# First attention of layer 1 through TensorE turns, waits on stored blocks, and values and half the keys computed in layer 0

## The edit

- Layer 0 begins on TensorE after three weight transfers instead of five; the two transfers of `wz` have a semaphore of their own that is waited for before the loop. The columns and the bias are loaded from ScalarE's queue, and ScalarE runs one small Exp first.
- In layer 0's last two batches TensorE also computes layer 1's `values(0, 0)`, one chunk at a time between other work, and after its last product the context part of keys 0 and 1. Layer 1 begins with the context part of keys 2 and 3, then turns the first latents, computes queries, and the latent part of the keys.
- For batch 0 VectorE handles the halves one after the other (maxima, normalise). Half 0 is turned by VectorE and DMA as before; half 1 is turned by TensorE (16 transposes in the four score banks) and copied by ScalarE. `attend(0)` waits for these copies for its second half.
- In all batches VectorE's turn of a half waits, block by block, until the half before has been stored to DRAM, and no longer until it has been read back.

```diff
 def layer0(nc, a, PS, sem, C, cols, rows, rows1, ident, hsum, halfs, s_const, s_ident, bn, load_x1, load_ctx1, l0_out,
-   weights1, s_w1):
+   weights1, s_w1, ctxT, s_ctx):
     stats, mv, bnt, s_bnv = bn
...
 s_w0 = sem("l0_weights_loaded")
+s_wz = sem("l0_output_weights_loaded")
 s_in = sem("l0_inputs_loaded")
...
         load(0)
-        sp.dma_start(cols[:, :], a["cols"]).then_inc(s_const, 16)
         for n in range(2):
-            sp.dma_start(bias2[n * HALF:(n + 1) * HALF, :], a["cols"][0:CI, 0:2]).then_inc(s_const, 16)
-            sp.dma_start(wz[n * HALF:(n + 1) * HALF, :], a["wz"][0:CI, :]).then_inc(s_w0, 16)
+            sp.dma_start(wz[n * HALF:(n + 1) * HALF, :], a["wz"][0:CI, :]).then_inc(s_wz, 16)
         sp.dma_start(hsum[:, :], a["hsum"]).then_inc(s_hsum, 16)
...
         TP, G, F, T, U, O = (ring(k) for k in ("tp", "g", "f", "t", "u", "o"))
-        pe.wait_ge(s_w0, 80)
+        pe.wait_ge(s_w0, 48)
         pe.wait_ge(s_ident, 3)
...
+        def first_values(c):
+
+            nc.tensor.matmul(PS[5][:, :], ctxT[:, c, 0:P], weights1[2][:, c, :], start=(c == 0), stop=(c == NC - 1))
+
+        def first_keys():
+
+            for m in range(2):
+                for c in range(NC):
+                    nc.tensor.matmul(PS[6][:, m * 256:m * 256 + P], weights1[1][:, c, m * P:(m + 1) * P], ctxT[:, c, 0:P],
+                                     start=(c == 0), stop=(c == NC - 1))
+
...
         g_proj(1)
+        pe.wait_ge(s_wz, 32)
         with pe.Fori(1, B - 1) as i:
...
         turn_probs(B - 2, (2, 3))
+        pe.wait_ge(s_w1, 16 * 12)
+        pe.wait_ge(s_ctx, 16)
+        pe.wait_ge(TP.free, TP.read(B - 1, 2))
+        first_values(0)
         out_y(B - 2)
...
         turn_probs(B - 1, (0, 1))
+        first_values(1)
         turn_probs(B - 1, (2, 3))
+        first_values(2)
         out_y(B - 1)
+        first_values(3)
         out_z(B - 1)
+        pe.wait_ge(G.free, G.read(B - 1, 1))
+        first_keys()
...
         TP, G, F, U, O = (ring(k) for k in ("tp", "g", "f", "u", "o"))
+        act.dma_start(cols[:, :], a["cols"]).then_inc(s_const, 16)
+        for n in range(2):
+            act.dma_start(bias2[n * HALF:(n + 1) * HALF, :], a["cols"][0:CI, 0:2]).then_inc(s_const, 16)
+        act.wait_ge(s_ident, 3)
+        nc.scalar.activation(y[:, 0:H2], halfs[:, :], ACT.Exp)
         act.wait_ge(s_const, 48)
...
 s_hold1 = sem("l1_score_wait_held")
+s_lat0 = sem("l1_first_latents_turned")
+s_hT0 = sem("l1_first_latents_copied")
+s_turn0 = sem("l1_first_probs_turned")
+s_copy0 = sem("l1_first_probs_copied")
...
 S = {k: (sem(f"l1_{k}_psum_ready"), sem(f"l1_{k}_psum_free")) for k in rings}
-FRONT = {5: ["v0", "q", "v1"], 6: ["k0", "next_latents"], 7: ["latents", "k1"]}
+FRONT = {5: ["v0", "q", "v1"], 6: ["k0", "next_latents"], 7: ["k1"]}
 LOOP = {5: ["q", "v0", "h0", "h3"], 6: ["k0", "tn", "h1", "out"], 7: ["k1", "v1", "h2", "next_latents"]}
...
-    if isinstance(i, int) and i == 0:
-        return slot(0, "latents")
     return slot(i - 1, "next_latents")
...
                 sp.sem_inc(s_hold, 1)
-                sp.wait_ge(s_probsT, MOVES * 2 * i)
+                sp.wait_ge(s_probsT, MOVES * (2 * i - 1))
                 sp.sem_inc(s_hold, 1)
-            for half in range(2):
+            for half in range(1 if isinstance(i, int) and i == 0 else 2):
                 heads = slice(HH * half, HH * half + HH)
-                n = 2 * i + half
+                n = 2 * i + half - (0 if isinstance(i, int) and i == 0 else 1)
                 for m in range(NB):
...
+        def first_latents():
+
+            pe.wait_ge(s_lat, 1)
+            for c in range(NC):
+                mm = nc.tensor.transpose(PS[0][:, c * P:(c + 1) * P], lat[:, c * P:(c + 1) * P], ident[:, :])
+            mm.then_inc(s_lat0, 1)
+
+        def context_keys():
+
+            ps = claim(slot(0, "k1"))
+            for e in range(2):
+                m = 2 + e
+                for c in range(NC):
+                    nc.tensor.matmul(ps[:, e * 256:e * 256 + P], k_w[:, c, m * P:(m + 1) * P], hT[:, c, 0:P],
+                                     start=(c == 0), stop=(c == NC - 1))
+
+        def latent_keys(half):
+
+            u = slot(0, f"k{half}")
+            for e in range(2):
+                m = 2 * half + e
+                for c in range(NC):
+                    mm = nc.tensor.matmul(PS[u.bank][:, e * 256 + P:(e + 1) * 256], k_w[:, c, m * P:(m + 1) * P], hT[:, c, P:2 * P],
+                                          start=(c == 0), stop=(c == NC - 1))
+            mm.then_inc(u.ready, 1)
+
+        def first_turns():
+
+            pe.wait_ge(SR.free, SR.read(0, NG))
+            for k in range(4):
+                pe.wait_ge(s_norm, HH // 2 + k + 1)
+                pe.sem_inc(s_hold1, 1)
+                for e in range(2):
+                    for n in range(NK):
+                        mm = nc.tensor.transpose(PS[k][:, (2 * e + n) * P:(2 * e + n + 1) * P], probs[:, HH + 2 * k + e, n * P:(n + 1) * P],
+                                                 ident[:, :])
+                mm.then_inc(s_turn0, 1)
+
...
             ps = claim(u)
-            copied(latents_slot(i))
+            if isinstance(i, int) and i == 0:
+                pe.wait_ge(s_hT0, 1)
+            else:
+                copied(latents_slot(i))
             for m in range(NC):
...
             pe.wait_ge(O.free, O.count)
+            first = isinstance(i, int) and i == 0
             for half in range(2):
-                pe.wait_ge(s_probsT, MOVES * (2 * i + half + 1))
+                if first and half:
+                    pe.wait_ge(s_copy0, 4)
+                else:
+                    pe.wait_ge(s_probsT, MOVES * (2 * i + half + 1 - (0 if first else 1)))
                 pe.sem_inc(s_hold1, 1)
...
                 keys(i, 1)
+                first_turns()
             attend(i - 1)
...
-        values(0, 0)
-        turn_latents(0)
+        pe.wait_ge(A[5].free, 1)
+        pe.sem_inc(slot(0, "v0").ready, 1)
+        claim(slot(0, "k0"))
+        context_keys()
+        first_latents()
         queries(0)
-        keys(0, 0)
-        keys(0, 1)
+        latent_keys(0)
+        latent_keys(1)
         scores(0, 0)
...
-        def batch(i, last=False):
+        def batch(i, first=False, last=False):
             copy_q(i)
             copy_k(i, 0)
+            if first:
+                copy_k(i, 1)
+                for k in range(4):
+                    first_copy(k)
             squares(i - 1)
-            copy_k(i, 1)
+            if not first:
+                copy_k(i, 1)
             for n in range(NK):
...
+        def first_copy(k):
+
+            act.wait_ge(s_turn0, k + 1)
+            for e in range(2):
+                h = HH + 2 * k + e
+                ac = nc.scalar.activation(probsT[:, :, :, h, :], PS[k][:, 2 * e * P:(2 * e + 2) * P]
+                                          .rearrange("p (n a i) -> p n a i", n=NK, i=D1), ACT.Copy)
+            ac.then_inc(s_copy0, 1)
+
         batch_norm(0, True)
+        act.wait_ge(s_lat0, 1)
+        nc.scalar.activation(hT[:, :, P:2 * P], PS[0][:, :].rearrange("p (c t) -> p c t", c=NC), ACT.Copy).then_inc(s_hT0, 1)
         copy_v(0, 0)
-        copy_latents(0)
         copy_q(0)
...
             exps(0, g)
-        with act.Fori(1, B - 1) as i:
+        batch(1, first=True)
+        with act.Fori(2, B - 1) as i:
             batch(i)
...
-            n = 2 * i + half
-            if not isinstance(n, int) or n > 0:
-                dve.wait_ge(s_probsT, MOVES * n)
-            dve.wait_ge(s_norm, HH // 2 * (n + 1))
+            n = 2 * i + half - (0 if isinstance(i, int) and i == 0 else 1)
+            dve.wait_ge(s_norm, HH // 2 * (2 * i + half + 1))
             dve.sem_inc(s_hold, 1)
...
             for m in range(NB):
+                if not isinstance(n, int) or n > 0:
+                    dve.wait_ge(s_blocks[m], 16 * n)
+                    dve.sem_inc(s_hold, 1)
                 nc.vector.transpose(turned[:, :, m, :, :], blocks[:, :, m, :, :]).then_inc(s_turned, 1)
...
         SR.begin(0)
-        for g in range(NG):
-            maxima(0, g)
-        probabilities(0)
+        for half in range(2):
+            for g in range(4):
+                maxima(0, 4 * half + g)
+            normalise(0, half)
+            if half == 0:
+                turn_probs(0, 0)
         with dve.Fori(1, B) as i:
...
 layer0(nc, a, PS, sem, C, cols, rows, rows1, ident, hsum, halfs, s_const, s_ident, bn, load_x1, load_ctx1,
-       l0_out, (q_w, k_w, v_w, out_w, mlp_w1, mlp_w2), s_w1)
+       l0_out, (q_w, k_w, v_w, out_w, mlp_w1, mlp_w2), s_w1, hT, s_ctx)
 layer1(nc, a, PS, sem, C, R, CS, ident, halfs, bn_scale, bn_shift, bn, (wyin, xin1, maski, hT), load_x1, load_ctx1,
...
```

## The computation

```python
# layer 0 (C = 128, CI = 64)
g_x = einsum('oc,bct->bto', Wg, x_this) + bg
theta = einsum('oc,bct->bot', Wtheta, x_this) + btheta
phi = einsum('oc,bct->bot', Wphi, x_other) + bphi
f_div_C = softmax(einsum('bci,bcj->bij', phi, theta))
y = einsum('bij,bjo->bio', f_div_C, g_x)
w_y = einsum('oc,btc->bot', Wz, y) + bz
w_y = gamma * (w_y - mean(w_y, (0, 2))) * rsqrt(var(w_y, (0, 2)) + EPS) + beta   # over all batches
latents = w_y + x_this
# layer 1 (16 heads of 32; x is the context)
h = concatenate([x, latents], axis=1)                 # 128 context rows, 128 latent rows
q = latents @ q_w + q_b
k, v = h @ kv_w + kv_b
attn = softmax(where(mask, einsum('bkhd,bnhd->bhkn', q, k) / DH, -inf))
attn_out = einsum('bhkn,bnhd->bkhd', attn, v) @ out_w + out_b + latents
out = gelu(rmsnorm(attn_out) @ mlp_w1 + mlp_b1) @ mlp_w2 + mlp_b2 + latents
# layers 2 (recurrent mixing) and 3 (grouped attention) follow
...
```

## Where the time went without the edit

| | |
|---|---|
| median of 3 runs | 2186.82 us (2186.16 to 2188.26) |
| the profiled execution's own time | 2186.22 us |
| its span in the trace | 2184.4 us |
| busy in the span | TensorE 2101.8 us (96%), VectorE 1178.7 (54%), ScalarE 1098.7 (50%), GpSimd 556.8 (25%) |
| layer 0, layer 1, layers 2 and 3 | about 0 to 186 us, 186 to 1080 us, the rest |
| TensorE busy and granted clock, 183.3 to 206 us | 16.69 of 22.70 us, 0.85 |
| the same, 206 to 250 us | 27.75 of 44.00 us, 0.77 |
| the same, 304 to 358 us (one batch of the loop of layer 1) | 54.00 of 54.00 us, 1.00 |
| issue of the first context tile, of the last `wz` | 2.74 us, 5.57 us |

### Profiler output for the unedited kernel

One profiled execution on the slowest core, in us unless ns is written; L12 is line 12 of the kernel. 1 busy time (PEld: TensorE's weight loads), 2 busy tenths in 40 slices (PEclk: granted clock), 3 DMA queues, 4 the chain that ended last, 5 costly groups with the idle time before them and its releaser, 6 DMA issues. The chain is left out here.

```text
span 2184.4 us, 56007 instructions
## 1 busy us (share of the span) xinstructions
PE 2101.8 (96%) x21728; PEld 1519.2 (70%) x21728; DVE 1178.7 (54%) x3275; ACT 1098.7 (50%) x3372; POOL 556.8 (25%) x573
## 2 busy tenths in 40 slices
PE   8997799999999999999899999999999999999987
PEld 3445577777777777777577787777777787778764
DVE  4774333333333333333355676666766666777655
ACT  4554344444444444444233566555556555556634
POOL 0001000000000000000144444444344444344430
PEclk9999899999999999999989999999999999999999
DMA  4541333333333333333450222222221222222121
GB/s 164 182 145 50 103 100 100 99 99 99 98 99 99 98 98 98 99 99 88 134 152 17 52 53 52 52 61 62 64 51 50 51 57 62 67 54 53 48 60 36
DMA packets 211422, 180.57 MB, mean 83 GB/s; under 512 B 92960, under 2 KB 171168, under 8 KB 208928
## 3 DMA queue, kind: packets, MB, share of 16 engines
q1 hardware_dynamic: 202080, 152.74, 27.3%
q0 software_dynamic: 2240, 12.58, 1.7%
q10 hardware_dynamic: 6912, 12.59, 1.5%
HBM read 96.04 MB, written 46.14 MB: 65 GB/s over the span
## 5 line engine op out<-in xcount | busy, mean ns | idle before, releaser
L790 PEld LDWEIGHTS bank<-normedT,mlp_w 128*128 128x128 f32 x2048 | 232.6, 193 | 11.0 <-issue 9.9
L790 PE MATMUL bank<-normedT,mlp_w 128*128 128x128 f32 x2048 | 238.5, 278 | 0.8 <-DVE normedT L1050 0.8
L800 PE MATMUL bank<-mlp_w,geluT 128*128 128x512 f32 x480 | 210.8, 592 | 0.0
L2265 ACT ACTIVATE scores_turned<-scores_turned,nmax 128x128 f32<-128x128 f32 x480 | 185.4, 391 | 22.8 <-DVE nmax L2522 22.8
L1734 POOL TENSOR_TENSOR k_even_odd<-k_even_odd,decay_products 128x512 f32<-128x512 f32 x80 | 94.2, 1177 | 274.1 <-PE quad L1936 136.4
L800 PEld LDWEIGHTS bank<-mlp_w,geluT 128*128 128x128 f32 x480 | 89.0, 190 | 100.9 <-issue 100.9
L1001 DVE CUSTOM_DVE_ANT_0 probs<-quad,neg_mask 128x256 f32<-128x256 f32 x256 | 90.8, 420 | 109.3 <-PE quad L745 109.3
L2422 DVE COPY_PREDICATED wkv_scores<-level_masks,quad 128x1024 f32<-128x1024 int32 x64 | 99.4, 1554 | 68.2 <-PE quad L1941 42.5
L913 ACT ACTIVATE probs<-probs,nmax 128x256 f32<-128x256 f32 x256 | 126.6, 496 | 12.2 <-DVE nmax L1001 11.7
L2522 DVE CUSTOM_DVE_ANT_0 scores_turned<-quad,mask 128x128 f32<-128x128 f32 x480 | 104.2, 286 | 40.5 <-PE quad L2055 40.4
L649 POOL COPY latents_b<-latents_b_next 128x512 f32<-128x512 f32 x16 | 9.8, 609 | 449.3 <-DVE l_x L1059 410.5
(11 more groups left out here) (272 smaller groups left out, 4366.7 us busy)
## 6 DMA issues: line engine op xcount, KB each, us to landing
l_blocks<-probs_turned_blocks SPq DMA_DIRECT2D x128, 256.0 KB, 2.7
probsT<-l_blocks SPq DMA_DIRECT2D x256, 128.0 KB, 3.5
probsT<-scores_turned SPq DMA_DIRECT2D x240, 64.0 KB, 2.0
scores_turned<-scores_turned SPq DMA_DIRECT2D x240, 64.0 KB, 2.0
mlp_w<-in_mlp_w POOLq DMA_DIRECT2D x8, 1024.0 KB, 5.5
x_in<-l_out SPq DMA_DIRECT2D x32, 256.0 KB, 3.6
x_in<-in_x SPq DMA_DIRECT2D x16, 256.0 KB, 2.7
ctx_in<-in_ctx SPq DMA_DIRECT2D x16, 256.0 KB, 2.9
```

Source lines behind the costliest of these rows:

```text
L790: mm = nc.tensor.matmul(ps[:, f * P:(f + 1) * P], mlp_w1[:, c, m * P:(m + 1) * P], nT[:, c, :], start=(c == 0), stop=(c == NC - 1))
L800: mm = nc.tensor.matmul(PS[u.bank][:, :], gT[:, f, :], mlp_w2[:, f, :], start=(f == 0), stop=(f == NF - 1))
L2265: ac = nc.scalar.activation(s, s, ACT.Exp, bias=nmax[:, k, 2 * c + e:2 * c + e + 1], scale=-1.0, accum_out=rsum[:, kv, gr:gr + 1])
```

## Measured

New time over old: 0.9877, so faster.

The changed kernel takes 2161.1 us (median of 4 runs, 2156.45 to 2161.9) against 2186.7 us (2186.16 to 2188.26): the ratio is 0.9877 (95% interval 0.986 to 0.9894, so it is faster), 25.6 us less. Its profiled execution took 2161.28 us, with a span of 2159.5 us.

What follows compares the result with a forecast made beforehand. It took the kernel to be bound by TensorE, with gains only at the seams where TensorE waits. The terms 2 + 3.4 + 11 + 3 + 2.3 gave 21.7 us saved, so 2165 us, range 2159 to 2172.

Steps and rivals of the forecast that it cites:

- Nothing in the loop: Loop of layer 1: TensorE is busy 54.00 of 54.00 us, so looser waits on stored blocks bring nothing.
- The danger that the forecast named: Layer 1's loop: stores beside read-backs make each of 14 batches wait 2.2 us, about 2196 us in all; given little chance.
- The first attention: Layer 1's first attention: first half turned about 2.8 us earlier, second half ready near 229.5 instead of 240.35; 11 us saved.
- The projection: Behind the first attention: 6.62 us at a granted clock of 0.77, against 3.60 in the loop; 3 us back.
- Values and keys in layer 0: Layer 0 to layer 1: latents' turn 1.4 us earlier, 3.5 us of keys moved ahead, 1.5 us back; net 3.4 us.
- the 1.5 us charged for queries at the lower clock: Start of layer 1: TensorE idles more before the queries and may run them at the lower clock, costing 1.5 us.
- The last batch: End of layer 1: VectorE's last turn waits 2.40 us for a read-back, TensorE 3.14 us for blocks; 2.3 us saved.
- The start: Start of layer 0: first product waits for the context tile, issued 2.8 us before wz's last transfer; 2 us saved.

## Review

### Why the prediction was right

The forecast was 2165 us (2159 to 2172) and faster; measured were 2161.1 us. Its terms added up to 21.7 us; the traces of the two kernels differ by 24.9. The main cause of the gain is that in batch 0 of layer 1 the second half of the probabilities no longer goes through VectorE's blocks, a store to DRAM and a read-back, but through TensorE and ScalarE. With only that put back, the kernel took 2172.75 us against 2159.9 for the changed one on the same chip, 12.9 us of the 28.3 that the change was worth there. In that run the second half's way took 11.5 us from the start of its turn to its first use (218.37 to 229.88), with no wait of VectorE for its buffer; before the change it took 11.1 us (229.22 to 240.35), behind a wait of 6.48 us for the buffer. From the first scores to the next values behind the projection, TensorE took 43.7 us before, 39.0 with that way put back, and 27.6 in the changed kernel on the same chip: 11.4 us are the way through DRAM with the slower products behind it, and 4.7 us remain for VectorE's handling one half after the other and for the wait for the buffer that went away.

- **Nothing in the loop.** The forecast said that the looser waits on stored blocks bring nothing in layer 1's loop, as TensorE was busy 54.00 of 54.00 us. The loop took 799.01 us before and 799.00 after. The danger that the forecast named, stores of one half slowing the read-back of the other by 2.2 us in each batch, is ruled out by the same number.
- **The first attention, 11 us forecast.** It was 13.1 us, from the first scores to the projection. The mechanism was right; the second half was ready sooner than forecast. The forecast had it ready at 229.5 us in the old trace's time, 23.5 us behind the first scores, and the first half 3 us earlier; measured, ScalarE's eight copies (2.31 us) ended 21.2 us behind the first scores, just as the first half's blocks were there and the attention began. With the order of VectorE's halves alone put back, the scores to the projection took 3.6 us longer.
- **The projection, 3 us forecast.** It was 2.95. These are the granted clocks by stretch, first of the kernel before, then of the changed one; in the kernel before, TensorE had been busy 3.87 of the 14.20 us ahead of the projection, and the clock was at 0.50 there, the lower of the two levels (1.2 and 2.4 GHz). The columns are busy time of TensorE, its weight loads, VectorE, ScalarE and GpSimd, then the clock, DMA share and GB/s:

```profile
229.00:243.20 14.20, 3.87 (x64) 3.02 (x64) 3.29 (x6) 0.00 (x0) 0.00 (x0) 0.50 0.70 185
243.20:250.00 6.80, 6.76 (x9) 2.90 (x10) 0.10 (x1) 0.00 (x0) 0.00 (x0) 0.56 0.00 0
```

```profile
206.00:250.00 44.00, 40.59 (x316) 32.05 (x317) 24.79 (x76) 24.52 (x74) 3.05 (x3) 1.00 0.31 84
```

- **Values and keys in layer 0, 3.4 us forecast.** They were worth 4.3 us between the traces and 4.6 us when they alone were put back. The term that was mis-sized is the 1.5 us charged for queries at the lower clock: the queries took 3.84 us as before (3.81), because the keys of the context ahead of them took the slow stretch (3.65 us, against 1.95 for as many at 180.82) while nothing else could be done. That this holds only by the timing shows in a run with only the beginning of layer 0 put back as it was: there the keys ran at the upper level (2.02 us), TensorE waited 1.74 us for the latents, and the queries did take 5.35 us, the 1.5 us more that the forecast had charged.
- **The last batch, 2.3 us forecast.** It was 3.9 between these two traces, as VectorE's turns now wait for the stores and not for the read-backs: TensorE's wait fell from 3.14 to 0.52 us, 2.6, and the projection from 5.25 to 3.67 us, which the forecast had left out. With the wait for the read-back put back alone, the wait was 3.21 us and the projection 6.69. The gain varies: the last attention to the last MLP took 12.0 to 14.9 us in the six traces that have the wait on stored blocks, with waits of 0.52 to 2.31 us, against 15.9 us before and 17.9 with the read-back wait.
- **The start, 2 us forecast.** It came out at 2.4 and by another cause than named. The first product is 1.2 us earlier (6.54 for 7.71); the other 1.2 us are TensorE's clock rising sooner in that execution. With the beginning put back as it was, the kernel took 2160.47 us (0.9882 of the kernel before, against 0.9877 and 0.9871 for the changed one). So that the forecast's 2 us came out was luck: only about 1.2 us are the change's own, and even these cannot be seen in the total (the first product starts at 6.14 to 6.65 us in five kernels with the new beginning, and at 7.71 and 7.82 in the two with the old one).
- **Layers 2 and 3, not in the forecast.** They gave 1.7 us back between these two traces, well within the range given below. In the group of block products of layer 2 there is a pause of 4.2 us in the changed kernel for which no wait is on record:

```profile
1105.33 0.78 PE L2037 MATMUL quad<-rT,k_even_odd 32*64 32x32 f32 x39 [0.42 <-DVE wkv_scores L2518]
1110.33 0.94 PE L2037 MATMUL quad<-rT,k_even_odd 32*64 32x32 f32 x25 [4.23 <-issue]
```

It is 3.2 to 5.4 us in the traces of all kernels that have the early values and keys, 1.1 us in the one without them, and 0.3 us before. It lies where the weights of layers 2 and 3 are loaded, with DMA engines nearly full (319 GB/s from 1100 to 1115 us), but they were nearly full at the same work before as well (286 GB/s from 1126 to 1140 us). What makes it is open: no run isolated it, and the stage from the first product of layer 2 to the end varied from 1094 to 1105 us between traces.

The chain through DRAM has two transfers in a row for each block. The page of the profile gives medians over the whole kernel of 2.6 us from issue to landing for the stores (256 KB) and 3.6 us for the read-backs (128 KB), 6.2 us for a pair. In the run with that way put back, the turn of the second half began at 218.37 us, the transfers were issued one after another from 219.11 to 225.68 us, and the half was used at 229.88 us. The Trainium skill, "DMA: Bandwidth & Descriptors", section "Anatomy of one DMA — SWDGE (gpsimd) path", gives a fixed cost of about 2 us for a transfer and a part that grows with its size, measured on another path than this one. By its fit an estimate is 2.6 us for 256 KB and 2.3 us for 128 KB: the stores agree with it, the read-backs took 1.3 us longer.

### What to carry to other kernels

In a loop in which one engine is full, look for the time at the seams: the first and the last batch have nothing to stand beside, and a layout change through DRAM whose time is hidden inside the loop (TensorE was busy 54.00 of 54.00 us there) is bare at the seam. For those batches take a way of fewer hops, even if it spends time of the engine that is full elsewhere: 1.9 us of TensorE turns bought 11 to 13 us. Count a wait of TensorE together with the slower products behind it. Work moved in between two waits can take over the slow stretch from the work behind it, as the keys of the context did here, but not in every execution; so read a gain of 1 or 2 us from several traces, stage by stage.

### What the runs showed of the hardware that was not expected

- TensorE's clock rose at different moments in executions with the same beginning. The group of four score products of batch 0 took 1.13 us in one trace of the changed kernel (at 11.59) and 2.08 us in another (at 11.46). From TensorE's first product to layer 0's last one, the traces took 174.3 to 174.5 us where that group was slow (three traces, the kernel before among them), 172.6 to 173.5 us where it was fast (four), and 170.2 us in the run with the old beginning, in which the products were fast again from 17.03 us on and not only from about 21 us. Layer 0's last product thus came at 178.04 to 180.81 us in the kernels with the change, a spread of 2.8 us, more than the earlier start gives. Part of it is lost again at the wait for the latents: the first scores of layer 1 came 0.4 us earlier in that run than in the changed kernel's first trace, not 1.9. The granted clock shows 1.00 for 6 to 12 us in all of them, so there only the lengths show the level. The Trainium skill, "TensorE: Matmul & The Clock Gate", Part 1, says that the number of slow products at the start varies from run to run of one kernel, and the traces agree: 2.08 us in one, 1.13 in the other.
- At the last attention of layer 1 the projection took 3.67 us after waits for blocks of 0.52, 0.58, 0.80 and 1.12 us, and 5.06 to 6.69 us after waits of 1.70 to 3.21 us. The wait itself varied between two executions of the same kernel, 0.52 and 1.12 us, and up to 2.31 us in kernels with the same last batch.
